# Last attention: score banks per head, three for the exponents and four for the maxima

## The diff under test

The exponents' banks are no longer held per step (two heads, two banks) but per head, in a ring of three single banks. A score matmul waits for the head three before it to have been read, each head is announced to ScalarE by itself, and ScalarE takes one 128x512 instruction per head in place of one of 128x1024 per step. The bank that this leaves goes to the maxima, whose ring has four.

```diff
@@ -414,7 +414,7 @@
 TOTAL3 = NP3 * STEPS3
 TURN3, FEEDS = 2, 4
 DEN = CH * NH3 // P
-E_RING, M_RING, PW_RING, O_RING = 2, 3, 6, 4
+E_RING, M_RING, PW_RING, O_RING = 3, 4, 6, 4
 
 
 BLOCKS = [(p, s if p < NP3 - 1 else NSB - 1 - s) for p in range(NP3) for s in range(NSB)]
@@ -558,7 +558,7 @@
 
     with ExitStack() as c:
         m = Memory(nc, c)
-        exp_ps, max_ps = m.ps(f"{tag}_exp_ps", [P, E_RING, 2, CH]), m.ps(f"{tag}_max_ps", [P, M_RING, CH])
+        exp_ps, max_ps = m.ps(f"{tag}_exp_ps", [P, E_RING, CH]), m.ps(f"{tag}_max_ps", [P, M_RING, CH])
         out_ps = m.ps(f"{tag}_out_ps", [P, CH])
 
         q = [q0_buf, qk_parts[0][0]]
@@ -703,23 +703,25 @@
                 B, p, s, j, q0 = work[e]
                 if j == 0:
                     pe.wait_ge(placed[B % 2], 64 * (B // 2 + 1))
-                if e >= E_RING:
-                    pe.wait_ge(weighted, e - E_RING + 1)
                 for u in range(2):
-                    rows = slice(u * HB, (u + 1) * HB)
-                    mm = pe.matmul(exp_ps[:, e % E_RING, u, q0:CH], kk[p % 2][rows, j * P:(j + 1) * P],
+                    rows, at = slice(u * HB, (u + 1) * HB), (2 * e + u) % E_RING
+                    if 2 * e + u >= E_RING:
+                        pe.wait_ge(weighted, 2 * e + u - E_RING + 1)
+                    mm = pe.matmul(exp_ps[:, at, q0:CH], kk[p % 2][rows, j * P:(j + 1) * P],
                                    q[p % 2][rows, s * CH + q0:(s + 1) * CH], start=True, stop=True)
+                    if j < SB * s:
+                        mm.then_inc(scored, 1)
                 if j >= SB * s:
                     d0 = (j - SB * s) * P
                     if e < 2:
                         pe.wait_ge(hidden_made, 1)
                     for u in range(2):
+                        at = (2 * e + u) % E_RING
                         if q0 < d0:
-                            pe.matmul(exp_ps[:, e % E_RING, u, q0:d0], k["ident16"][:, :], hidden[:, :], start=False, stop=True,
+                            pe.matmul(exp_ps[:, at, q0:d0], k["ident16"][:, :], hidden[:, :], start=False, stop=True,
                                       skip_group_check=True)
-                        mm = pe.matmul(exp_ps[:, e % E_RING, u, d0:d0 + P], k["ident16"][:, :], k["causalT16"][:, :],
-                                       start=False, stop=True, skip_group_check=True)
-                mm.then_inc(scored, 1)
+                        pe.matmul(exp_ps[:, at, d0:d0 + P], k["ident16"][:, :], k["causalT16"][:, :],
+                                  start=False, stop=True, skip_group_check=True).then_inc(scored, 1)
 
             def maximum(n):
                 B, p, s, t, ck = tops[n]
@@ -760,7 +762,7 @@
                 B, p, s, j, q0 = work[e]
                 if j == 0 and B:
                     pe.wait_ge(emitted, B)
-                pe.wait_ge(weighted, e + 1)
+                pe.wait_ge(weighted, 2 * e + 2)
                 for u in range(2):
                     at, r = ((2 * p + u) * QT + j) * (D3 + 1), j % 2 * HB + 32 * u
                     mm = pe.matmul(out_ps[r:r + 32, q0:CH], v_all[:, at:at + 32], weights[:, e % PW_RING, u, q0:CH],
@@ -829,9 +831,10 @@
                     copy_out(B - 1)
                 if e >= PW_RING:
                     act.wait_ge(used, e - PW_RING + 1)
-                act.wait_ge(scored, e + 1)
-                act.activation(weights[:, e % PW_RING, :, q0:CH], exp_ps[:, e % E_RING, :, q0:CH], ACT.Exp, scale=scale)\
-                   .then_inc(weighted, 1)
+                for u in range(2):
+                    act.wait_ge(scored, 2 * e + u + 1)
+                    act.activation(weights[:, e % PW_RING, u, q0:CH], exp_ps[:, (2 * e + u) % E_RING, q0:CH], ACT.Exp, scale=scale)\
+                       .then_inc(weighted, 1)
             copy_out(NB3 - 1)
 
         @block.vector
```

## The program it belongs to

```python
# x is t, the tokens of the network: (2, 4096, 128); N_HEAD = 8, D_HEAD = 16
def _L3_attn_ref(x, w_attn, w_proj):
    Bt, Tt, Ct = x.shape
    qkv = x @ w_attn
    q, k, v = jnp.split(qkv, 3, axis=-1)
    q = q.reshape(Bt, Tt, N_HEAD, D_HEAD)
    k = k.reshape(Bt, Tt, N_HEAD, D_HEAD)
    v = v.reshape(Bt, Tt, N_HEAD, D_HEAD)
    scale = 1.0 / jnp.sqrt(jnp.float32(D_HEAD))
    att = jnp.einsum('bqhd,bkhd->bhqk', q, k) * scale
    causal = jnp.tril(jnp.ones((Tt, Tt), dtype=bool))
    att = jnp.where(causal[None, None, :, :], att, -jnp.inf)
    att = jax.nn.softmax(att, axis=-1)
    out = jnp.einsum('bhqk,bkhd->bqhd', att, v).reshape(Bt, Tt, Ct)
    return out @ w_proj
...
t = t + _L3_attn_ref(_ln_t(t), L3_attn_w_attn, L3_attn_w_proj)
```

## Baseline

| what | value |
|---|---|
| time, median of 3 (lowest to highest) | 2683.06 us (2682.48 to 2692.78) |
| profiled execution's own time | 2693.26 us |
| its span, slowest core (cores 0 to 7) | 2691.3 us (2665.6 to 2691.3) |
| busy over the span | PE 87%, DVE 73%, ACT 56%, POOL 30% |
| exponents of the last attention (L833), first to last start | 1511.7 to 2357.6 us |
| busy in 2000 to 2100 us | PE 95.94, DVE 87.87, ACT 67.86 us of 100 |
| granted TensorE clock in 2000 to 2100 us | 1.00 of full speed |

### One profiled run, no edit

How to read it: one execution, slowest core, us unless ns; L and a number is a source line. 1 busy time by engine, 2 the same in 40 slices (tenths; PEclk the granted TensorE clock), 3 DMA queues, 4 the chain that set the end, 5 groups by cost and what they waited for, 6 DMA issues and landing times. The chain is left out here.

```text
span 2691.3 us, 38992 instructions; the slowest of 8 cores (2665.6 to 2691.3 us)
## 1 busy us (share of the span) xinstructions
PE 2344.6 (87%) x13181; PEld 1259.4 (47%) x13181; DVE 1975.4 (73%) x3774; ACT 1500.5 (56%) x2763; POOL 808.5 (30%) x620
## 2 busy tenths in 40 slices
PE   4989966777888789999789999999999999975998
PEld 3766732233333236777565433333333333323666
DVE  6767764999999966766566788788888877564443
ACT  4877854655555545567403255566666676623653
POOL 2223231998888940000444200000000000031442
PEclk9999987999999899999899599999999999978889
DMA  3000001222222200000001500010010000126551
GB/s 111 2 2 2 2 22 36 79 83 99 80 79 95 83 4 1 1 1 1 9 1 26 150 5 29 29 41 20 6 41 21 3 5 14 38 78 206 140 146 50
DMA packets 60696, 124.06 MB, mean 46 GB/s; under 512 B 11068, under 2 KB 39076, under 8 KB 54820
## 3 DMA queue, kind: packets, MB, share of 16 engines
q1 hardware_dynamic: 59204, 108.93, 13.1%
q0 software_dynamic: 1104, 12.26, 1.6%
q10 hardware_dynamic: 192, 0.39, 0.1%
HBM read 94.87 MB, written 23.27 MB: 44 GB/s over the span
## 5 line engine op out<-in xcount | busy, mean ns | idle before, releaser
L849 DVE TENSOR_REDUCE l3s_part_max<-l3s_max_ps 128x1 f32<-128x512 f32 (+3 forms) x1152 | 673.8, 639 | 173.5 <-PE l3s_max_ps L743 115.7
L833 ACT ACTIVATE l3s_weights<-l3s_exp_ps 128x1024 f32<-128x1024 f32 (+1 forms) x576 | 518.1, 953 | 361.1 <-PE l3s_exp_ps L710 232.3
L2491 PE MATMUL ss_y_ps<-ss_hc,ident 128*128 128x512 f32 x512 | 266.1, 645 | 68.0 <-DVE ss_hc L2680 28.4
L2625 POOL TENSOR_TENSOR ss_drive<-ss_dx,ss_b_row 128x1024 f32<-128x1024 f32 x128 | 313.4, 2466 | 33.3 <-DVE ss_h L2670 31.4
L2670 DVE TENSOR_TENSOR_SCAN ss_h<-ss_decay,ss_state,ss_drive 128x512 f32<-128x512 f32 x256 | 313.8, 1265 | 4.5 <-POOL ss_hc L2608 2.5
L766 PE MATMUL l3s_out_ps<-l3s_weights,l_v_all 128*32 128x512 f32 (+3 forms) x2304 | 304.2, 591 | 0.0
L2557 ACT ACTIVATE ss_decay<-ss_delta,mb_a 128x512 f32<-128x512 f32 x256 | 175.2, 690 | 184.4 <-DVE ss_h L2670 184.3
L627 POOL TENSOR_TENSOR l_part<-l_q,l_k 128x512 f32<-128x512 f32 x8 | 10.2, 1270 | 842.9 <-DMA l_k<-l_ctx 842.9
L743 PE MATMUL l3s_max_ps<-l_k,l_q 48*128 48x512 f32 (+3 forms) x576 | 200.7, 504 | 22.3 <-DVE l3s_part_max L849 16.5
L743 PE MATMUL l3s_max_ps<-l_part 48*128 48x512 f32 (+3 forms) x576 | 182.5, 460 | 16.4 <-DVE l3s_part_max L849 11.1
L2491 PEld LDWEIGHTS ss_y_ps<-ss_hc,ident 128*128 128x128 f32 x512 | 98.2, 201 | 187.3 <-issue 73.8
(11 more groups left out here) (374 smaller groups left out, 4517.2 us busy)
## 6 DMA issues: line engine op xcount, KB each, us to landing
ss_b_row<-ss_rows_dram SPq DMA_DIRECT2D x32, 1024.0 KB, 4.8
stu_toep_raw<-stu_spectra SPq DMA_DIRECT2D x128, 136.0 KB, 3.2
ss_c_row<-ss_rows_dram SPq DMA_DIRECT2D x32, 256.0 KB, 5.0
l_qk<-l_part POOLq DMA_DIRECT2D x4, 2048.0 KB, 15.7
stu_u_freq<-ot_u_hat SPq DMA_DIRECT2D x32, 256.0 KB, 4.1
lf_u<-stu_u_freq SPq DMA_DIRECT2D x32, 256.0 KB, 3.4
l_ctx<-l3s_out SPq DMA_DIRECT2D x128, 34.0 KB
l_part<-l_qk SPq DMA_DIRECT2D x32, 128.0 KB
```

The costliest lines, as they stand in the source:

```text
L833: act.activation(weights[:, e % PW_RING, :, q0:CH], exp_ps[:, e % E_RING, :, q0:CH], ACT.Exp, scale=scale)\
L849: dve.tensor_reduce(part_max[:, u, t, ck:ck + 1], max_ps[:, g % M_RING, 0:width], AX, ALU.max).then_inc(reduced, 1)
L2491: mm = pe.matmul(y_ps[:, half, :], k["ident"][:, :], hc[:, g % HC_RING, half, :], start=(n == 0), stop=(n == NST - 1), skip_group_check=True)
L2625: pool.tensor_tensor(drive[:, g % U_RING, :, :], dx[:, c % 2, :, :], row, ALU.mult).then_inc(S["driven"], 1)
```

## Timing with the edit

Slower: a run takes 4.9% more time than it did.

The changed kernel takes 2813.89 us (2811.55 to 2823.08; 2682.77 before), a ratio of 1.0489 [1.0466, 1.0513]: slower by 131 us. The prediction was 2785 us in a range of 2740 to 2825. In some executions, whatever the kernel, the cores of one die run at a lower granted clock, and times and ratios here leave those out; with the one such execution after, the median is 2818.48 us.

A forecast was written before the change was run, and what follows sets the result against it. TensorE's program order was taken to bound the last attention: about 200 of 288 batches lose 0.45 us (90 us), early and short diagonal ones some 0.15 us (13 us), taking 2682.77 to 2785 us, range 2740 to 2825.

The forecast's parts named there:

- The path of a batch: Last attention, TensorE in order: fourth score waits for the first head's exponents, starts near 1.6 us; batch 3.15 to 3.2 us.
- the copy: The 128x512 copy in the earlier profile, from which a single bank was put at about 0.6 us of ScalarE time.
- The way back to TensorE: Hand-over from ScalarE's finished exponents to TensorE's fourth score, put at 0.13 us, as behind a reduction.
- The stop for the maxima's third bank goes: TensorE's one stop inside a batch, at the fourth maximum, disappears because four banks let all four maxima go out.
- ScalarE's added work is off the path: ScalarE's four instructions of 0.6 in place of 1.94 us per batch stay below the batch time.
- The sum: Loss over 288 batches: 0.45 us in about 200, 90 us; some 0.15 us in early and short diagonal ones, 13 us.
- the diagonal: Short diagonal batches of the last attention, put with the early ones at some 0.15 us each, 13 us together.
- The forecast other side: Wait hidden behind matmuls in flight, VectorE's 2.48 us bounds the batch, 63 us back, 2620 us; faster 0.05.

## Looking back

### Why the prediction was right, and where its sum was too small

The main cause of the loss is TensorE's wait for ScalarE inside each batch of two steps. With three banks for four scores, the fourth score needs the bank that the first has just filled; TensorE works in order, so two maxima and eight value matmuls stand behind it. The full batch went from 2.70 to 3.13 us, and the stops of TensorE's matmuls for exponents from 10 to 281. Giving the exponents a fourth single bank, taken back from the maxima, with the split of the instruction kept, brought the batch to 2.71 us and the kernel to 2678.60 and 2701.48 us, beside 2677.67 to 2697.93 us for the kernel before. Keeping the three banks and only issuing the fourth score after the late maxima brought it to 2717.81 us from 2813.89.

Point by point:

- **The path of a batch** (the fourth score waits for the first head's exponents, and the rest of the batch stands behind it): right. The fourth score was put near 1.6 us after the start and came at 1.47; the batch was put at 3.15 to 3.2 us and took 3.13. A single bank cost ScalarE 0.60 us by itself (median 597 ns), as the copy had shown. The way back to TensorE was put too long, at 0.13 us behind a reduction, which divides a run of four reductions by four. Single reductions overlap (one takes 0.68 us, two in a row 1.29), and the fourth score started 0.65 us after the first exponents did, so the way back is some 0.05 us.
- **The stop for the maxima's third bank goes**: right, from 25.9 to 0.2 us of TensorE's idle time. But it bought nothing in a full batch: with three banks for the maxima beside the three for the exponents the batch took 3.14 us, since VectorE works off the first two tiles while TensorE waits for ScalarE.
- **ScalarE's added work is off the path**: right. It was 43.5 us more busy (561.6 against 518.1), and with the fourth exponent bank and the same split no loss clear of the scatter remained.
- **The sum, 0.45 us for about 200 batches and 0.15 us for the early and the short diagonal ones, 103 us in all**: too small, and the term that was too small is the diagonal. On core 7, with a granted clock of 0.97 over the stage, the exponents ran from 1495.6 to 2453.5 us, 957.9 us; before, on core 0 at 0.98, 837.6 us (1508.4 to 2346.0). That is 120 us. Cut at the first score of each batch, the 64 batches with a causal mask on their scores took 231.7 us against 196.9 on these two cores, 0.54 us more each in place of 0.15; the other 224 took 729.7 against 644.3, 0.38 us more each, 85 us, where the sum put some 94 on them.
- **The clock**: missing from the sum, a second step that failed. The prediction has no term for it and priced every batch at one clock. On the core with the longest span after (core 1), the exponents ran for 985.4 us (1509.7 to 2495.1) at 0.93, 27.5 us longer than on core 7, with granted clocks of 0.88 in 1700 to 1800 us and 0.76 in 2400 to 2500 us. Before, that core (core 7, at 0.96) took 845.9 us, 8.3 us longer than core 0. So of the 139.5 us between these two cores some 120 are the waits in the batches, and the other 19 or so go with the clock. That the stops lower the clock in the changed kernel is suggested and not shown: in core 1's windows from 1900 to 2400 us TensorE was busy 84.6 to 86.5 of each 100 us, where the kernel before had 94.5 to 95.9 in 1800 to 2300 us. A test on the same stop was made with three banks for both rings: 2954.53 us, and 2849.65 us when two matmuls into the idle bank filled the stop of each batch. In the changed kernel itself this was not tried, for it has no idle bank to fill.

The Trainium skill, "TensorE: Matmul & The Clock Gate", Part 1, says that "the default state is throttled, and activity releases the throttle"; the run with the stop filled agrees, in which 576 matmuls more per core went with a granted clock of 0.98 in place of 0.62 (core 0, 1800 to 1900 us).

Two diagonal batches in a row, before (core 7) and then after (core 1), both at a granted clock of 1.00:

```profile
1914.21 0.50 PE L743 MATMUL l3s_max_ps<-l_k,l_q 48*128 48x512 f32 x2
...
1917.21 0.50 PE L743 MATMUL l3s_max_ps<-l_k,l_q 48*128 48x512 f32 x2
...
1920.05 0.50 PE L743 MATMUL l3s_max_ps<-l_k,l_q 48*128 48x512 f32 x2
```

```profile
1961.17 0.50 PE L745 MATMUL l3s_max_ps<-l_k,l_q 48*128 48x512 f32 x2
...
1962.17 1.09 ACT L836 ACTIVATE l3s_weights<-l3s_exp_ps 128x512 f32<-128x512 f32 x2 [1.39 <-PE l3s_exp_ps L723]
...
1962.82 0.44 PE L710 MATMUL l3s_exp_ps<-l_part 64*128 64x384 f32 x1 [0.32 <-ACT l3s_weights L836]
...
1963.19 0.29 PE L723 MATMUL l3s_exp_ps<-causalT,ident 128*128 128x128 bf16 x2
...
1964.94 0.50 PE L745 MATMUL l3s_max_ps<-l_k,l_q 48*128 48x512 f32 x2
...
1968.29 0.50 PE L745 MATMUL l3s_max_ps<-l_k,l_q 48*128 48x512 f32 x2
```

They went from 3.00 to 3.77 and from 2.84 to 3.35 us. Here ScalarE gets the first head only after its mask (L723), 1.00 us after the start in place of 0.82 in the full batch at 2004.06 us, so the fourth score starts at 1.65 us, and the masks of its step stand behind it as well.

The forecast other side, a wait hidden behind matmuls in flight and 2620 us, did not come: in the full batch TensorE's matmuls stood idle for 0.51 us ahead of the fourth score.

### What to carry to other kernels

A ring that holds fewer tiles than the producer issues in one go makes the producer wait for its own consumer within the batch, and on an engine that works in order everything behind pays: count the tiles of a batch against the ring before moving a bank. If the ring must be short, put independent work ahead of the tile that will wait; here that order alone took about 100 us off. Price the batches that are not the common case from rows of their own: here the 64 with a mask lost more than the full ones. And where a change makes TensorE stop more often, price the granted clock as well as the wait.

### What was not expected of the hardware

- Adding matmuls to a waiting TensorE made a kernel faster: 2954.53 to 2849.65 us, with the granted clock of core 0 in 1800 to 1900 us at 0.98 in place of 0.62.
- Taking the fourth PSUM bank from the maxima's ring, with three left for the exponents, cost 131 us or more (2823.08 at most to 2954.53 at least), though a full batch at full clock took 3.13 us with four banks and 3.14 with three. Batches at full clock do not tell what a buffer is worth if the clock does not hold.
- Splitting ScalarE's 128x1024 instruction into two of 128x512 cost little in a row: four took 2.06 us, where two of the double width took 1.94. One by itself takes 0.60 us, so in a row they overlap.
